# Reordering the K stage, the first sums and the last output tile of a fused attention and FFN kernel

**Profile.** One profiled execution on the slowest core, in us unless ns is written; L12 is line 12 of the kernel. 1 busy time (PEld: TensorE's weight loads), 2 busy tenths in 40 slices (PEclk: granted clock), 3 DMA queues, 4 the chain that ended last, 5 costly groups with the idle time before them and its releaser, 6 DMA issues.

```text
span 460.4 us, 5764 instructions
## 1 busy us (share of the span) xinstructions
PE 430.1 (93%) x2070; PEld 198.7 (43%) x2078; DVE 247.7 (54%) x396; ACT 220.6 (48%) x402; POOL 176.1 (38%) x216
## 2 busy tenths in 40 slices
PE   1889898799998999899999999999999999999995
PEld 1334354344453444344444444444444444444442
DVE  4779988855849996855345201434540134364126
ACT  5998887643686747761344341023534101353310
POOL 2698899766633436615100090210007212000400
PEclk9999999899999999999999999999999999999999
DMA  8771425002122222023200000230000004000002
GB/s 276 248 275 49 138 65 210 0 3 91 14 79 91 92 93 93 0 91 108 76 1 0 1 0 0 70 114 2 0 0 1 0 29 154 1 0 0 1 0 92
DMA packets 15435, 29.47 MB, mean 64 GB/s; under 512 B 1712, under 2 KB 1712, under 8 KB 15408
## 3 DMA queue, kind: packets, MB, share of 16 engines
q1 hardware_dynamic: 15408, 29.12, 19.3%
HBM read 24.92 MB, written 4.19 MB: 63 GB/s over the span
## 4 chain that ended last, share of the span: by engine, by line
PE 62%; ACT 2%; DVE 1%; issue 1%; DVEq 0%; ACTq 0%
PE ring_b L1111 24%; PE ring_a L1111 21%; PE ring_b L1183 9%; PE ring_b L1182 8%; ACT yy L548 1%; ACT wd L564 1%; ACT wo_hi L535 1%; DVE wd L825 0%; DVE msum L821 0%; DVE yy L969 0%; DVE yy L973 0%; DVE yy L977 0%; PE sums L1095 0%; DVE wu L825 0%; DVE ssqp L734 0%
## 5 line engine op out<-in xcount | busy, mean ns | idle before, releaser
L611 ACT ACTIVATE work<-ring_a,ngs 128x512 f32<-128x512 f32 x48 | 33.0, 687 | 109.5 <-PE ring_a L1111 109.3
L1183 PE MATMUL ring_b<-wd,fu 128*128 128x512 bf16 x192 | 72.8, 379 | 0.4
L1111 PE MATMUL ring_b<-xt_hi,wu 128*128 128x512 f16 x192 | 72.8, 379 | 0.0
L1111 PE MATMUL ring_b<-xt_lo,wu 128*128 128x512 f16 x192 | 72.8, 379 | 0.0
L1111 PE MATMUL ring_a<-xt_lo,wg 128*128 128x512 f16 x192 | 72.8, 379 | 0.0
L1111 PE MATMUL ring_a<-xt_hi,wg 128*128 128x512 f16 x192 | 72.7, 379 | 0.0
L1182 PE MATMUL ring_b<-wd,fu 128*128 128x512 bf16 x184 | 69.7, 379 | 1.5 <-ACT wd L564 1.5
L923 DVE TENSOR_TENSOR fu<-work,fu 128x512 f16<-128x512 f32 x36 | 24.9, 692 | 63.8 <-ACT fu L617 63.8
L958 DVE TENSOR_TENSOR raw<-ring_b,ds_row 128x512 f32<-128x512 f32 x16 | 10.9, 690 | 70.4 <-PE ring_b L1183 70.4
L1111 PE MATMUL ring_b<-fu 128*128 128x512 f16 x192 | 45.7, 389 | 2.7 <-DVE ring_b L860 2.7
L917 DVE SCALAR_TENSOR_TENSOR work<-ring_b,nus,work 128x512 f32<-128x512 f32 x48 | 35.7, 745 | 14.8 <-PE ring_b L1111 14.8
(11 more groups left out here) (131 smaller groups left out, 783.4 us busy)
## 6 DMA issues: line engine op xcount, KB each, us to landing
x_in<-x SPq DMA_DIRECT2D x16, 256.0 KB, 2.8
raw<-x SPq DMA_DIRECT2D x16, 256.0 KB, 2.8
out<-yy SPq DMA_DIRECT2D x16, 256.0 KB, 2.0
raw<-gate_w SPq DMA_DIRECT2D x3, 1024.0 KB, 5.7
raw<-up_w SPq DMA_DIRECT2D x3, 1024.0 KB, 5.7
raw<-down_w SPq DMA_DIRECT2D x3, 1024.0 KB, 5.4
raw<-w_qk_t SPq DMA_DIRECT2D x4, 256.0 KB, 4.6
raw<-w_qk_t SPq DMA_DIRECT2D x1, 1024.0 KB, 7.2
```

Source lines behind the costliest of these rows:

```text
L611: nc.scalar.activation(silu_g[:, n % 2, :], ring_a[a % NA][:, :], ACT.Silu, scale=ngs[:, i:i + 1])\
L1111: last = pe.matmul(dst, lhs, rhs, start=start and n == 0, stop=stop and n == len(terms) - 1)
L1183: last = pe.matmul(dst[:, :], fu_lo[:, i, c:c + P], wd[:, i, :], start=False, stop=(i == IB - 1))
```

**Old kernel.**

- time, median of 3 runs: 462.43 us (462.31 to 463.38)
- profiled execution: 462.19 us, span 460.4 us
- TensorE (PE) busy: 430.1 us, 93%
- VectorE (DVE) busy: 247.7 us, 54%
- ScalarE (ACT) busy: 220.6 us, 48%
- GpSimd (POOL) busy: 176.1 us, 38%
- DMA engines: 29.47 MB, mean 64 GB/s

**Computes.**

```python
# K, Q, V from QKV = xn @ W_in.T + b_in; Q and K rotated in their first 256 features
A = jnp.sum(feature_map(K) * V, axis=-2)        # feature_map: x / |x|, row by row
Y = A[:, None, :] * Q
s = Y @ W_out.T + b_out + xn                    # xn = layernorm(x)
gate = silu((xn @ f8(gate_w)) * gate_scale)     # f8: rounded to float8_e4m3fn
up = (xn @ f8(up_w)) * up_scale
g = silu(((gate * up) @ f8(down_w)) * down_scale)
return x + s * g
```

**Change tried.** ScalarE empties the transpose bank before it normalises the tile three ahead, and not behind the square of K. The K weight's squares are taken by ScalarE for one block and by VectorE for three (two and two before), its sum stands ahead of the first transposes on TensorE, and the first K weight block is scaled before the first transposed tile is taken. The gram of the second batch's first tile is issued one tile later, together with the next one. The sums over partitions "a" and "f1" are issued one gate and up block later. In the last chunk GpSimd computes (xn + b_out) * g + x ahead of time, so that VectorE needs two steps for a tile and not three; the last tile is multiplied, finished and stored in two halves of 256 columns, the second one in another bank.

```diff
             def store(t):
+                if t == NT - 1:
+                    for h in range(2):
+                        sp.wait_ge(out_ready, t + h + 1)
+                        cols = half_of(h)
+                        sp.dma_start(out[t * P:(t + 1) * P, cols], yy[:, t % 3, cols]).then_inc(out_stored[t % 3], 16)
+                    return
...
+            def gated_residual(t):
+                pool.wait_ge(xb_ready, t + 1)
+                pool.wait_ge(g_ready, t + 1)
+                n = done(pool.tensor_tensor(xb[:, t % TPC, :], xb[:, t % TPC, :], gg[:, t % TPC, :], ALU.mult))
+                pool.wait_ge(pool_done, n)
+                pool.tensor_tensor(xb[:, t % TPC, :], xb[:, t % TPC, :], xf[:, t % TPC, :], ALU.add)\
+                    .then_inc(xbg_ready, 1)
...
         @block.scalar
...
             normalise(0)
-            sum_squares("k", 2)
+            weight_high("k", 0, 1)
             evacuate_turned(0)
-            weight_high("k")
+            weight_high("k", 1, KC)
...
             for t in range(NT):
+                if t + 2 < NT:
+                    evacuate_turned(t + 2)
                 if t + LAG < NT:
                     xn_high(t + LAG)
                     normalise(t + LAG)
                 square_k(t)
-                if t + 2 < NT:
-                    evacuate_turned(t + 2)
...
         @block.vector
...
-                    if j == NCH - 1:
-                        dve.wait_ge(yg_ready, t + 1)
-                        dve.tensor_tensor(yy[:, t % 3, :], yy[:, t % 3, :], xf[:, t % TPC, :], ALU.add)\
+            def take_last_out():
+
+                j, y = NCH - 1, SC["y0"] + (NCH - 1) // 2
+                for t in range(j * TPC, NT):
+                    b = PLACE_B[("out", j, t % TPC)]
+                    dve.wait_ge(g_ready, t + 1)
+                    dve.wait_ge(out_stored[t % 3], 16 * (t // 3))
+                    parts = [half_of(h) for h in range(2)] if t == NT - 1 else [slice(0, D)]
+                    for h, cols in enumerate(parts):
+                        bank = ring_a[0] if h else ring_b[b % NB]
+                        dve.wait_ge(b_full, b + h + 1)
+                        dve.scalar_tensor_tensor(yy[:, t % 3, cols], bank[:, cols], inv[:, y:y + 1],
+                                                 gg[:, t % TPC, cols], ALU.mult, ALU.mult).then_inc(y_ready, 1)
+                        dve.wait_ge(y_ready, t + h + 1)
+                        dve.wait_ge(xbg_ready, t - j * TPC + 1)
+                        dve.tensor_tensor(yy[:, t % 3, cols], yy[:, t % 3, cols], xb[:, t % TPC, cols], ALU.add)\
                             .then_inc(out_ready, 1)
 
             statistics(0)
-            k_square(1)
-            xn_low(0)
-            squared = k_square(3)
+            for k in range(1, KC):
+                squared = k_square(k)
             dve.wait_ge(dve_done, squared)
             add_squares("k")
+            xn_low(0)
             statistics(1)
...
         @block.tensor
...
-                    if j == 0 and i == 1:
+                    if j == 0 and i == 2:
                         sum_partitions("a")
-                    if j == 0 and i == 2:
+                    if j == 0 and i == 3:
                         sum_partitions("f1")
...
+                    last = j == NCH - 1 and t == TPC - 1
+                    for h, cols in enumerate([half_of(h) for h in range(2)] if last else [slice(0, D)]):
+                        if h:
+                            pe.wait_ge(silu_ready, IB * NCH)
+                            dst = ring_a[0]
+                        terms = []
+                        for m in (2, 3, 0, 1):
+                            hi, lo = y_hi[:, m, c:c + P], y_lo[:, m, c:c + P]
+                            terms += [(hi, wo_hi[:, m, cols]), (hi, wo_lo[:, m, cols]), (lo, wo_hi[:, m, cols])]
+                        products(dst[:, cols], terms).then_inc(b_full, 1)
...
+            sum_partitions("k")
             transposes(0)
-            sum_partitions("k")
             for t in range(NT):
                 k_tile(t)
                 if t + 2 < NT:
                     transposes(t + 2)
-                if t >= LAG:
+                if t >= LAG and t != TPB + LAG:
+                    if t == TPB + LAG + 1:
+                        gram(TPB)
                     gram(t - LAG)
```

More of the change, by code:

```diff
@@ L252, in build @@
         xb_ready = sem("xb_ready")
+        xbg_ready = sem("xbg_ready")
         y_ready = sem("y_ready")
@@ L286, in squares_place, with half_of @@
             return split_of(kind)[0]
+        def half_of(h):
+            return slice(h * D // 2, (h + 1) * D // 2)
         def raw_of(key):
@@ L392, in _ @@
             for n in range(3):
-                sp.wait_ge(out_stored[n], 16 * len(range(n, NT, 3)))
+                sp.wait_ge(out_stored[n], 16 * (len(range(n, NT, 3)) + (n == (NT - 1) % 3)))
         @block.gpsimd
@@ L508, in _ @@
                         finish(t)
+                else:
+                    for t in range(j * TPC, (j + 1) * TPC):
+                        gated_residual(t)
         @block.scalar
@@ L554, in weight_high @@
                 act.wait_ge(scale_ready, SPLIT.index(kind) + 1)
-                act.wait_ge(split_squares_ready, {"k": 2, "q": 6, "o": 10}[kind])
+                act.wait_ge(split_squares_ready, {"k": 1, "q": 5, "o": 9}[kind])
                 for k in range(k0, k1):
@@ L732, in add_squares @@
                 else:
-                    dve.wait_ge(split_squares_ready, {"k": 2, "q": 6, "o": 10}[name])
+                    dve.wait_ge(split_squares_ready, {"k": 1, "q": 5, "o": 9}[name])
                 dve.tensor_reduce(ssqp[:, cols], ssq[:, cols, :], AX_X, ALU.add).then_inc(ssqp_ready, 1)
@@ L1033, in _ @@
                 take_down(j)
-                take_out(j)
+                if j < NCH - 1:
+                    take_out(j)
+            take_last_out()
         @block.tensor
```

**Effect.** New time over old: 1.0055, so slower.

| | time, median | against before |
|---|---|---|
| before | 462.42 us (5 runs, 462.31 to 463.38) | |
| after | 464.53 us (5 runs, 464.30 to 465.76) | 1.0055, 95% interval 1.004 to 1.007 |

The change makes the kernel 2.1 us slower (0.55%), where 9.5 us less were forecast. The profiled execution took 464.53 us, with a span of 462.7 us, 2.3 us more than before.

A forecast was written before the change was run, and what follows sets the result against it. The prediction took TensorE as the bound, busy 430 of 460 us. Its terms, 4.0 + 4.4 + 1.4 + 1.2 - 0.4 - 1.1 = 9.5 us won, gave 453.0 us, range 450.0 to 457.5.

The forecast's parts named there:

- The bank emptied first: K stage: transposes wait 7.2 us for ScalarE to empty their bank; emptying it ahead of the normalisations wins 4.0 us.
- The prediction's own path to a slower kernel: K stage: ScalarE waits for each transpose before normalising, 0.4 us slower on sixteen tiles, ending at 464 us; slower 0.05.
- The late gram: Second batch's first gram: one tile later, the 2.7 us bank wait and 1.0 + 0.7 us of clock go: 4.4 us.
- The later sums: The sum that waits 1.4 us for a_root comes a block later, winning 1.4 us.
- The end: Behind the last product: two half-width VectorE steps, about 1.0 us, replace three whole-width ones, winning 1.2 us.
- The head: Kernel's start: first xt evacuation waits behind the first K weight block, K squares save VectorE little; 0.4 us lost.
- Given back later: Later stages, above all the down weights: TensorE arrives sooner and meets new waits, giving back about 1.1 us.

**Why the prediction was wrong.**

**The main cause.** The first 105 us of the kernel, the K stage, go through 16 tiles of 128 rows: transposes, product with the K weight, and three tiles later the product of K and normalised x, the gram. Moving the gram of the second batch's first tile (tile 8) one tile later is what makes the kernel slower. TensorE's wait of 2.7 us for the banks that VectorE reads could not be won by moving the gram behind it: the gram ran from 83.63 us on, bank by bank, in the gap in which VectorE's queue held everything else up. Moved away, it leaves a gap of 4.35 us ahead of tile 14's transposes, and then still has to be done, at the lower clock (3.0 us lost in the changed kernel against 1.7 before; 1.4 and 1.5 us in two other kernels with the late gram). Alone in the kernel before, the move took 464.42 us beside 462.92 (ratio 1.0026, 1.0006 to 1.0045); put back in a kernel that otherwise had ScalarE's old order, it gave back 3.1 us (464.57 to 461.47).

**The bank emptied first: forecast 4.0 us won, measured 1.5 us lost or nothing.** ScalarE empties the transpose bank ahead of its two normalisations of a later tile. This was the largest error beside the gram. The prediction read the 7.2 us for which the transposes waited on ScalarE as time that an earlier emptying would give back. The wait fell to 0.6 us, as forecast, and came back in waits of 11.9 us in all for VectorE's low half of the normalised x (4.35 us of them at tile 14), since emptying first puts the bank and the two normalisations (0.81 us each) into one loop with the low half and the next transposes. It lost 1.0 us at each of tiles 3 and 4, whose transposes came 4.1 us behind the last ones in place of 3.1. There TensorE has only a tile's K products (2.6 us) between two transposes, as the first gram comes with the fourth tile. With the gram in its old place the kernel took 462.98 us with this order and 461.47 with the old one, a cost of 1.5 us; with the late gram the order costs nothing that shows (464.53 against 464.57): its lag is down to 0.1 us at tile 14, and the clock loses the same in sum (3.0 and 3.1 us), though at different places. No run had this order alone in the kernel before. The prediction's own path to a slower kernel had ScalarE waiting for each transpose before it normalises, which is this mechanism, but priced it at 0.4 us on each of sixteen tiles; it was 2.0 us in two tiles and did not grow after them. Its 464 us does not follow from that price either: 16 x 0.4 = 6.4 us is less than the 9.5 us won, and even without the 4.0 us of this term it comes to 463.3 us. That 464 us is near the measured time is chance.

**The late gram: forecast 4.4 us won, measured 1.2 to 3.1 us lost.** The step that failed is that with the gram one tile later the wait of 2.7 us and the 1.7 us lost to the clock behind it should both go. It asked what TensorE waited for, and not what it would do instead. The next work, tile 14's transposes, needs a low half that VectorE makes behind four bank reads of 0.65 us each and K of tile 11. With only the bank reads moved behind that low half, the changed kernel took 462.38 us in place of 464.53, and the wait fell from 4.35 to 2.51 us. The transposes of tile 12 to those of tile 15 then took 21.6 us in place of 24.9, 1.1 us less than the 22.7 of the kernel before: the late gram could win, but only with VectorE's order changed too. That the clock falls behind the wait was read rightly (0.50 and 0.64 in the changed kernel too), but how much it takes does not follow from the wait's length: 1.7 us behind 2.7 us, and 3.0, 1.4 and 1.5 us behind 4.35, 4.36 and 4.37 us. The Trainium skill, page "TensorE: Matmul & The Clock Gate", part 1, says that the throttled state is the default and that activity releases it. This trace agrees in part: the clock is back at 1.00 in the window from 96 us, after TensorE has worked from 88.8 us on; but the profile shows 1.00 in the idle first 8 us as well.

**The later sums: forecast 1.4 us won, measured 0.3 us lost in the traces.** Two sums over partitions were issued one block later. The wait of 1.4 us for the root of A's sum did go. (It lies at 141 us, behind the K stage to which the forecast confined all waits.) But VectorE works there almost without a gap, from the first block of the first chunk to the last of the second weight piece's squares: 23.0 us before (133.14 to 156.14 us) and 23.3 after (137.02 to 160.34). TensorE met the end of that chain with waits of 1.4 and 0.5 us before, and with one of 2.4 us after. Waiting at another place is not waiting less. The single wait was also followed by a spell at the lower clock at 160 us in four profiled kernels with the later sums, though not in the changed kernel's own profile; the three kernels with the old place of the sums show none. From that sum to the last product it is 300.7 to 300.9 us with the spell and 299.2 us without.

**The end: forecast 1.2 us won, measured 1.9 us.** The mechanism was right and the term too small. VectorE's steps behind the last product took 0.94 us in place of 2.20, which is the term as forecast; left out was the store. From VectorE's last step to the end of the span it was 2.14 us with a half-width last store, and 2.81 us with a whole one: 0.67 us more.

**The head: forecast 0.4 us lost; open.** The transposes of tile 2 start at 18.07 us after and at 18.06 before, but in the other five kernels with the new head at 18.43 to 19.10 us, and at 18.80 in another with the old one. With head and end alone the kernel is 1.2 us faster (0.9974, 0.9959 to 0.9988) where the end is worth 1.9 by the traces, so the head may cost some tenths. No run had the head alone. Both profiles with the new head and both old orders of the K stage show a spell at the lower clock at 32 to 36 us (0.58 and 0.60), and the two kernels with the old head show none. But both are profiles of runs with a lower clock (0.993 and 0.989) than most runs of the same kernels (0.996 in eight of twelve and eight of ten), and the kernel before too had 0.993 or less in eight of 23 runs on one chip and in two of 31 on the other; whether the head brings such spells was not tried.

**Given back later: forecast 1.1 us.** The wait for the down weights is 1.5 us before and after, and did not grow, since nothing arrived earlier.

The sum that was forecast to be minus 9.5 us thus had two large terms with the wrong sign (4.0 and 4.4), one that came to slightly less than nothing (1.4), and only the end as a gain. The chance of 0.05 for slower was far too low for a sum whose three largest terms all took a wait as recoverable without following what stood next in the queue.

**What to carry to other kernels.**

A wait in the profile is worth its length only if the instruction that comes next is ready earlier than the wait's end; before moving work out of a gap, look up when the next instruction's inputs are made, in the order of the engine that makes them. Work that can start piece by piece, as banks come free, is good filling for a gap that another engine's queue makes; moving the producer's less urgent steps back was the remedy here (462.38 in place of 464.53 us). Waits that share one busy engine as their cause are not added up: take away one and the others grow, and of two delays the larger hides the smaller.

**What the runs showed of the hardware.**

- A mid-kernel wait of TensorE can cost clock beside its own length, and not in proportion to it. Behind the wait of 2.7 us the granted clock fell for one spell that lost 1.7 us, and behind the wait of 4.35 us the loss was 3.0 us in the changed kernel; behind 4.36 us with ScalarE's old order the window from 88 to 92 us shows 0.57 for 3.31 us of work, 1.4 us.
- The same wait of 2.41 us at the sum "f2" was followed by a spell in some profiles (0.57 and 0.66 in the window from 160 to 164 us) and by none in the changed kernel's. The granted clock of whole runs of one kernel went in steps, 0.996 or 0.989 with the gram put back alone, and the times with it: 461.9 to 463.1 us at 0.996, 465.0 to 466.0 us at 0.989.
- The store of half a tile's columns (128 KB) ended 0.67 us sooner behind VectorE's last step than that of the whole tile (256 KB).
